# Attention shares kept in SBUF instead of PSUM, and one ELU step moved from ScalarE to VectorE

### Which function is being tuned?

```python
h = (x @ W.T).reshape(N, H, C)                      # H=4, C=64
a_s = jnp.einsum('nhc,hc->nh', h, att_src)
a_d = jnp.einsum('nhc,hc->nh', h, att_dst)
e = jax.nn.leaky_relu(a_s[src] + a_d[dst], NEG_SLOPE)
m = jax.ops.segment_max(e, dst, num_segments=N)
p = jnp.exp(e - m[dst])
denom = jax.ops.segment_sum(p, dst, num_segments=N)
alpha = p / (denom[dst] + 1e-16)
msg = alpha[:, :, None] * h[src]
out = jax.ops.segment_sum(msg, dst, num_segments=N)
out = out.reshape(N, H * C) + bias
out = jax.nn.elu(out) + x
```

### What does the change do?

In `weigh` the shares (the capped exponential times a factor) are written back in place to the SBUF tile `alphas` and no longer to PSUM bank 0, and the three multiplies read them there; so these now have two inputs in SBUF. This applies to both stages. In `CloseFirst` the smaller part of the ELU, exp(min(o, 0)), was made by two ScalarE operations, Relu(-o) and Exp(-that); now VectorE forms min(o, 0) right after it adds the bias, and ScalarE does one Exp. That applies to the first stage only.

```diff
@@ by_edges
         alphas = [k.sb(ctx, [128, W, 4]) for _ in range(2)]
-        shares = k.PS[:, 0, 0:4 * W].rearrange("p (w h) -> p w h", h=4)
@@ weigh
                     e.wait_ge(*logit_exp.at(b + 1))
-                    e.scalar_tensor_tensor(shares, al[:, :, :], CAP,
+                    e.scalar_tensor_tensor(al[:, :, :], al[:, :, :], CAP,
                                            terms[:, :, 8:9].broadcast_to([128, W, 4]), ALU.min,
                                            ALU.mult).then_inc(*vs.by())
...
-                        e.tensor_tensor(v, v, shares[:, w0:w1, :].unsqueeze(3).broadcast_to([128, w1 - w0, 4, 65]),
+                        e.tensor_tensor(v, v, al[:, w0:w1, :].unsqueeze(3).broadcast_to([128, w1 - w0, 4, 65]),
                                         ALU.mult).then_inc(scaled_token.sem, 1)
@@ CloseFirst.signals
-        self.vs, self.o_made, self.low_made, self.low_exp = (
-            k.sig(s) for s in ("vstep", "o_made", "low_made", "low_exp"))
+        self.vs, self.low_made, self.low_exp = k.sig("vstep"), k.sig("low_made"), k.sig("low_exp")
@@ CloseFirst.vector_first
         e.tensor_tensor(o[:, :, :], o[:, :, :], self.bias[:, :].rearrange("p (h c) -> p h c", c=64),
-                        ALU.add).then_inc(*self.o_made.by())
+                        ALU.add).then_inc(*vs.by())
+        e.wait_ge(*vs.now())
+        e.tensor_scalar(self.o2[:, :, :], o[:, :, :], 0.0, None, ALU.min).then_inc(*self.low_made.by())
@@ CloseFirst.scalar
-        e.wait_ge(*self.o_made.at(b + 1))
-        e.activation(self.o2[:, :, :], self.o[:, :, :], ACT.Relu, scale=-1.0).then_inc(*self.low_made.by())
-        e.wait_ge(*self.low_made.now())
-        e.activation(self.o2[:, :, :], self.o2[:, :, :], ACT.Exp, scale=-1.0).then_inc(*self.low_exp.by())
+        e.wait_ge(*self.low_made.at(b + 1))
+        e.activation(self.o2[:, :, :], self.o2[:, :, :], ACT.Exp).then_inc(*self.low_exp.by())
```

### Where does the old version spend its time?

One profiled execution on the slowest core, in us unless ns is written; L12 is line 12 of the kernel. 1 busy time (PEld: TensorE's weight loads), 2 busy tenths in 40 slices (PEclk: granted clock), 3 DMA queues, 4 the chain that ended last, 5 costly groups with the idle time before them and its releaser, 6 DMA issues. The chain is left out here.

```text
span 4477.3 us, 68167 instructions
## 1 busy us (share of the span) xinstructions
PE 3570.5 (80%) x23854; PEld 3133.4 (70%) x23854; DVE 2767.1 (62%) x7730; ACT 1648.2 (37%) x4318; POOL 1263.6 (28%) x1266
## 2 busy tenths in 40 slices
PE   4777774645787776997999999799999599959696
PEld 3556653543666665784888888689999599949596
DVE  6899895563888848873777777742234533353444
ACT  1344442112344444562666666621111123220132
POOL 6777751545777710000000000000000122200164
PEclk8787786877888888999999999999998799979798
DMA  5455533244555554500000000053444311154324
GB/s 157 132 157 143 157 109 105 77 118 108 145 152 149 157 146 119 142 6 15 1 1 1 1 1 1 12 127 107 124 117 145 120 38 37 35 127 112 131 72 131
DMA packets 196559, 418.28 MB, mean 93 GB/s; under 512 B 54821, under 2 KB 127659, under 8 KB 195840
## 3 DMA queue, kind: packets, MB, share of 16 engines
q1 hardware_dynamic: 135296, 250.07, 19.7%
q0 software_dynamic: 60928, 164.04, 13.1%
HBM read 329.61 MB, written 84.35 MB: 92 GB/s over the span
## 5 line engine op out<-in xcount | busy, mean ns | idle before, releaser
L810 POOL DMA_INDIRECT sb<-features,sb x850 | 839.8, 988 | 262.2 <-issue 256.9
L1925 PE MATMUL ps<-sb 128*128 128x125 f32 x5400 | 688.4, 283 | 73.9 <-DVE sb L1984 73.2
L1925 PEld LDWEIGHTS ps<-sb 128*128 128x128 f32 x5400 | 636.5, 191 | 125.8 <-DVE sb L1984 115.2
L2211 PE MATMUL ps<-sb 125*125 125x256 f16 x5000 | 571.6, 275 | 15.8 <-DVE sb L2311 15.8
L2211 PEld LDWEIGHTS ps<-sb 125*125 125x125 f16 x5000 | 559.2, 138 | 21.0 <-issue 16.1
L136 POOL IOTA sb<- 128x56 f32 (+9 forms) x30 | 5.5, 218 | 1699.6 <-POOLq L1642 1608.8
L1951 ACT ACTIVATE sb<-ps 128x125 f32<-128x125 f32 x1350 | 359.8, 276 | 255.5 <-PE ps L1925 255.5
L2916 ACT ACTIVATE sb<-ps,sb 128x128 f32<-128x128 f32 x784 | 220.4, 376 | 546.7 <-PE ps L2844 546.7
L1100 PE MATMUL ps<-sb 128*125 128x260 f32 x1700 | 384.8, 385 | 15.5 <-PEq L1098 15.0
L1100 PEld LDWEIGHTS ps<-sb 128*125 128x125 f32 x1700 | 317.9, 188 | 96.7 <-issue 45.1
L2844 PE MATMUL ps<-sb 128*128 128x128 f32 x3136 | 381.5, 277 | 2.2 <-DVE sb L2885 2.2
(11 more groups left out here) (321 smaller groups left out, 5307.2 us busy)
## 6 DMA issues: line engine op xcount, KB each, us to landing
sb<-adj SPq DMA_DIRECT2D x125, 683.6 KB
neg<-sb SPq DMA_DIRECT2D x25, 683.6 KB
adj<-sb SPq DMA_DIRECT2D x25, 683.6 KB
sb<-neg SPq DMA_DIRECT2D x25, 683.6 KB
sb<-rows_y SPq DMA_DIRECT2D x30, 560.0 KB
sb<-in_L_ffn_W SPq DMA_DIRECT2D x16, 1024.0 KB, 12.6
sb<-features,sb POOLq DMA_INDIRECT x850
sb<-adj SPq DMA_DIRECT2D x125, 79.3 KB
```

The source lines that it names most:

```text
L810: e.indirect_dma_start(hgs[i % 4][:, w, :], None, k.HR, indirect(ids[i % 3][:, w:w + 1])).then_inc(*hg_in[i % 4].by(16))
L1925: return e.matmul(k.PS[:, b, 0:NC], V[:, y, row, :], self.old_h(n)[:, y, :], start=False, stop=y == 1, skip_group_check=True)
L2211: m = e.matmul(self.k.PS[0:P, v % 2, 0:D], self.ads[v % self.RING][:, j * P:j * P + P], part[:, j, :], start=j == 0 and x == 0, stop=j == ...
```

### What were the times without the change?

| what | value |
|---|---|
| time, median of 3 runs | 4481.78 us (4479.03 to 4482.76) |
| the profiled execution's own time | 4479.03 us |
| its span in the profile | 4477.3 us |
| GpSimd (POOL) busy | 1263.6 us, of which feature gathers (L810) 839.8 us |
| VectorE (DVE) busy | 2767.1 us, 62% of the span |
| ScalarE (ACT) busy | 1648.2 us, 37% |
| TensorE (PE) busy | 3570.5 us, 80% |
| first stage of `by_edges` | about 130 to 700 us of the span |
| second stage | about 1100 to 1650 us of the span |

### What was expected?

The prediction took GpSimd's gathers to pace both edge stages, with VectorE nearly full. It summed 25 x 1.2 + 25 x 1.7 = 72 us, took 68 for end blocks, and predicted 4550 us, between 4510 and 4585.

### What happened to the run time?

Change in run time: +0.99%.

| | before | after |
|---|---|---|
| time, median | 4482.27 us (4 runs) | 4523.43 us (4 runs) |
| ratio | | 1.0099 (95% interval 1.0086 to 1.0111) |
| the profiled execution's own time | 4479.03 us | 4526.74 us |
| its span | 4477.3 us | 4525.0 us |
| GpSimd busy | 1263.6 us | 1325.0 us |

The change costs 41 us, 1%. That is at the low end: the median of all 16 runs of the changed kernel is 4527.0 us, 45 us above before. GpSimd's 61 us more lie in the feature gathers, 901.2 us for 839.8. The multiply kept its length. Three rows of groups of the page and its line view (busy, mean ns, idle before): the gathers, and the two widths of the multiply, to be read beside the earlier trace rows.

What follows compares the result with a forecast made beforehand.

Steps and rivals of the forecast that it cites:

- That a gather waits for a running two-input operation: Both edge stages: a gather wanting SBUF while a VectorE operation with two SBUF inputs runs waits for its end.
- That the multiply keeps its length: Big multiply of both edge stages: keeps its length with the small operand in SBUF; 150 of them, 1684 ns mean.
- The size in the second stage: Second edge stage: gathers passing later beside the three multiplies lose 1.7 us a block, over 25 blocks.
- That one gather gets in at each end of a multiply: Both edge stages: gathers pass at 1.63, 3.26 and 4.89 us instead of about 0.6, 1.9 and 3.1.
- That GpSimd paces both stages: Two edge stages of 25 blocks: GpSimd's gathers, 17 a block at 1.30 us, set 22.1 us; VectorE nearly full.
- The first stage's 1.2 us a block, 30 us: First edge stage: 1.2 us lost a block over 25 blocks, VectorE there being nearly as slow as GpSimd.
- That ScalarE has slack: First stage's 25 blocks: ScalarE, losing one operation, has slack; VectorE gains one of about 0.4 us plus 0.04 gap.
- The forecast of +68 us: Whole kernel: both stages' losses sum to 72 us, taken as 68 for blocks at the ends; slower 0.90.

### Why the kernel became slower, and what of the prediction held

**The main cause of the 41 us.** The three large multiplies of a block read their second operand (the share of each edge and head) from SBUF instead of PSUM. With two inputs in SBUF they hold up the gathers that GpSimd issues: each gather that comes up while one runs waits for its end. With three multiplies of up to 1.78 us, gathers took 1.51, 1.39 and 1.37 us for 0.95. With all 17 columns in one operation of 4.76 us, one gather took 5.42 us. The same operation with its small operand in PSUM left 148 of the 152 gathers that began inside it under 1.00 us. Cut into 17 operations of one column, with the shares in SBUF, it left most at 1.05 us. So the wait follows the length of the single operation, and for the multiply it needs the second SBUF input. The second stage, which the gathers pace, grew by 26.3 us, and the first by 14.9, which is 41.2 us in the two. With the shares moved alone the kernel took 34 us more, 25.5 of it in the second stage; with only the ELU's minimum moved to VectorE it took 12 us more, 9.3 of it in the first.

The Trainium skill says this in "SBUF — State Buffer", section "Who interferes with whom": a VectorE instruction with two SBUF inputs contends with a GpSimd instruction that reads SBUF. The traces agree, with 5.42 us against 0.95 us for a gather whose row numbers lie in SBUF. That section also says that issue order decides who blocks. Where the multiply comes first, this holds. Where the gather comes first, it does not hold for operations with two SBUF inputs: in the kernel before, an add with both inputs in SBUF ran its usual 0.42 us wholly inside a gather of 0.95 us (timeline), and in the changed kernel none of the multiplies that began inside a gather took longer for it (1.773 to 1.784 us at the larger width).

```profile
311.32 0.95 POOL L810 DMA_INDIRECT sb<-features,sb  x1 [0.30 <-issue]
311.43 0.42 DVE L975 TENSOR_TENSOR sb<-sb 125x260 f32<-125x260 f32 x1
```

**That a gather waits for a running two-input operation.** The prediction read this from one pair in the trace before: an add begun at 358.88 us, a gather begun inside it at 358.94 that took 1.18 us. Right. In each stage of the changed kernel 69 gathers began inside one of the multiplies, and every one of them ended 0.82 to 1.08 us after the multiply in which it began.

**That the multiply keeps its length.** Right: 1779 ns for 1775 at the larger width.

**The size in the second stage.** The prediction took 1.7 us a block, 42 us in all; it was 26.3 us, 1.05 a block. The term was too large by more than half. That one gather gets in at each end of a multiply was right. The 1.7 was too large (and its own figures, 4.89 - 3.1, give 1.8): the prediction let the first gather come up 0.6 us after the multiplies begin, and it came up 0.85 us after on average, so it had less to wait. The 69 gathers of the 23 blocks in which gathers run beside the multiplies took 35.5 us more than 0.95 us each, 1.5 a block. And the prediction left out that something is given back. A gather also waits behind VectorE's integer operations (L542). Before, 22 gathers of the second stage began inside one and took 1.31 us on average; in the changed kernel the shifted gathers mostly miss them, and 11 began inside one and took 0.98 us. Two stretches of the second stage, before and after (timeline):

```profile
1318.22 1.04 DVE L542 TENSOR_SCALAR sb<-sb 125x782 int32<-125x782 int32 x2
1318.28 1.32 POOL L810 DMA_INDIRECT sb<-features,sb  x1 [0.30 <-issue]
...
1319.79 0.57 DVE L542 TENSOR_SCALAR sb<-sb 125x782 int32<-125x782 int32 x1 [0.53 <-ACT sb L566]
1319.90 1.32 POOL L810 DMA_INDIRECT sb<-features,sb  x1 [0.31 <-issue]
```
```profile
1343.36 1.37 POOL L807 DMA_INDIRECT sb<-features,sb  x1 [0.30 <-issue]
1343.57 1.04 DVE L542 TENSOR_SCALAR sb<-sb 125x782 int32<-125x782 int32 x2
...
1345.03 0.95 POOL L807 DMA_INDIRECT sb<-features,sb  x1 [0.30 <-issue]
1345.14 0.57 DVE L542 TENSOR_SCALAR sb<-sb 125x782 int32<-125x782 int32 x1 [0.53 <-ACT sb L566]
...
1346.28 0.99 POOL L807 DMA_INDIRECT sb<-features,sb  x1 [0.30 <-issue]
```

Two gathers of 1.32 us before became 0.95 and 0.99 us. Over the stage the integer operations gave back 7.6 us of the 35.5, and other short waits some 1.6. The stage's gathers were busy 445.2 us for 418.9, and that net 26.3 us is just what the stage grew by.

**That GpSimd paces both stages.** Wrong for the first; this is the step that failed. VectorE sets the pace there: with only the minimum moved to it, that stage grew by 9.3 us, as long as the 25 new operations took (9.2). The prediction argued from gathers that wait for nothing, in a stretch of the first stage. But VectorE waited for no gather there either, while in the second stage it did, 25 times, 53.0 us (before) and 71.6 us (after). The waits of VectorE in the second stage, before and after:

```profile
DVE sb L919 <- DMA sb<-features,sb: 53.0, 25, 19.0
```
```profile
DVE sb L916 <- DMA sb<-features,sb: 71.6, 25, 18.9
```

In the first stage before, the last gather was issued at 632.4 us and VectorE took up that block at 656.2: the gathers ran 24 us ahead. The changed kernel's gathers took 35 us more in that stage, but the lead fell to 3.5 us, and only 14.9 us came through.

**The first stage's 1.2 us a block, 30 us.** Wrong in size and in cause; it was 14.9 us. The minimum alone made the stage 9.3 us longer (25 operations of 0.37 us on the engine that sets the pace), and the whole kernel 12 us. The shares alone made it 4.9 us longer, by about as much as VectorE's one-hot comparisons grew (425 short operations that build the matrices for TensorE's sums): 78.3 us for 73.2. The records show that they meet gathers at other moments: 157 of the 425 comparisons, for 109 before, began in the 0.2 to 0.6 us before a gather's end, where one takes 0.37 to 0.39 us on average and not 0.25. No run moves the gathers alone, so this is a finding of one pair of traces.

**That ScalarE has slack.** Right: taking one operation from it in each block gave nothing back.

The forecast of +68 us had the direction and the mechanism of the larger part right, and its range held the 4523 us; both terms of the sum were too large, and the first stage's rested on the wrong engine.

### What carries over to other kernels?

While GpSimd issues gathers, a long VectorE operation with both inputs in SBUF is not free even if its own duration does not change. Put the smaller operand in PSUM, and judge such a change by the mean duration of the gathers (988 ns before, 1060 after), not by that of the multiply. An engine that waits for nothing is not thereby the one that sets the pace; ask whether its consumer ever waits for it, and how far ahead it runs. Where a loss on one engine is hidden by such a lead, one more operation on the other engine costs its full time.

### What did the runs show of the hardware that was not expected?

- A gather lets a VectorE operation with two SBUF inputs run at full speed (0.42 us inside the gather's 0.95), but is itself held until such an operation ends, up to 5.43 us. It is held only if the operation runs at one moment near the gather's start: one that began 0.06 us into an add of 0.42 us took 1.18 us, one that began 0.11 us ahead of an add of the same length took 0.95 us, and so did one that began 0.05 us ahead of a multiply of all 17 columns that ran 4.76 us.
- A gather holds VectorE's one-hot comparisons up in turn, at a later moment. In the first stage of the kernel before, 109 that began 0.2 to 0.6 us before a gather's end took 0.37 us on average and up to 0.50; the other 316 took 0.25.
- VectorE's multiplies of 260 elements followed one another at 0.34 us (17 in 5.86 us, each 0.42 us long), against 0.29 us for a column's share of the three large ones (4.89 / 17). The 14 more operations cost 0.97 us, 0.07 us each.
- Joining the three multiplies to one cost 116 us without longer gathers. TensorE's sums could no longer begin after the first six columns, and in the second stage VectorE waited 64.2 us for them, against 6.0 before.
